# Order of VectorE's work at a batch's boundary in an attention stage between two expert layers

## The diff under test

`center` is split into two functions, one for the maxima of half a group and one for the subtraction of half a group. In the first step behind a finished batch, the calls on VectorE change places: the statistics of the group ahead come before the reciprocals of the key sums; those reciprocals and the masking of the context come behind the head sums; the softening comes ahead of the matrix's scaling by the reciprocals; and the two maxima and two subtractions of the next group, which stood at the start of the second step, now stand between the steps of the matrix. The other engines' programs are the same.

```diff
--- before.py
+++ after.py
@@ -1471,18 +1471,27 @@
             def heads_of(j):
                 return qb[:, j % 2].rearrange("p t (h d) -> p (t h) d", d=DH)
 
+            def head_max(b, j, k):
+
+                part = slice(k * 2 * H, (k + 1) * 2 * H)
+                dve.wait_ge(at.q, 2 * (QUADS * b + j) + k + 1)
+                ch.mark(dve.tensor_reduce(qmax[:, part], by_head(bank[2 + k][:, :]), AX.X, ALU.max))
+
+            def less_max(b, j, k):
+
+                part = slice(k * 2 * H, (k + 1) * 2 * H)
+                ch.wait()
+                wait_for(dve, at.qlo, QUADS * b + j - 1)
+                i = dve.tensor_tensor(heads_of(j)[:, part], by_head(bank[2 + k][:, :]), bc(qmax[:, part], 2, DH), sub)
+                if k == 1:
+                    i.then_inc(at.cent, 1)
+
             def center(b, j):
 
-                q, q3 = QUADS * b + j, heads_of(j)
-                part = [slice(k * 2 * H, (k + 1) * 2 * H) for k in range(2)]
                 for k in range(2):
-                    dve.wait_ge(at.q, 2 * q + k + 1)
-                    ch.mark(dve.tensor_reduce(qmax[:, part[k]], by_head(bank[2 + k][:, :]), AX.X, ALU.max))
-                ch.wait()
-                wait_for(dve, at.qlo, q - 1)
+                    head_max(b, j, k)
                 for k in range(2):
-                    i = dve.tensor_tensor(q3[:, part[k]], by_head(bank[2 + k][:, :]), bc(qmax[:, part[k]], 2, DH), sub)
-                i.then_inc(at.cent, 1)
+                    less_max(b, j, k)
 
             def sum_heads(b, j):
 
@@ -1529,35 +1538,37 @@
 
             def body(b, steps):
                 for j in steps:
-                    far, _, _, now, _, done = quads(b, j)
+                    far, _, turned, now, _, done = quads(b, j)
                     m = b - 1 if in_batches(b - 1) else None
                     chain = m is not None and j == 0
                     last = isinstance(b, int) and b == B - 1
                     first = now and opens(*now)
                     if first:
                         stats(*far)
-                    if now:
+                    if now and not (m is not None and j == 1):
                         center(*now)
                     if last and j == QUADS - 2:
                         first_norm(ch_b, parts_b)
-                    if chain:
-                        m2_sums(m)
                     if far and not first:
                         stats(*far)
-                    if chain:
-                        m2_ctx(m)
                     if done and j == 1:
                         finish(done[0], 0)
                     if now:
                         sum_heads(*now)
                     if chain:
-                        m2_out(m)
-                        m2_top(m)
+                        m2_sums(m)
+                        m2_ctx(m)
                     if now:
                         soften(*now)
                     if chain:
+                        m2_out(m)
+                        head_max(*turned, 0)
+                        m2_top(m)
+                        head_max(*turned, 1)
                         m2_scale(m)
+                        less_max(*turned, 0)
                         m2_lo(m)
+                        less_max(*turned, 1)
                     if last and j == QUADS - 3:
                         dve.wait_ge(at.lo, made(B * QUADS))
                         first_stats(ch_b, parts_b)
```

## What the kernel has to compute

```python
x = x + 0.5 * ffn(layernorm(x))      # 8 experts, top 2
x = x + attn(layernorm(x))           # x is (4, 2048, 256), 16 heads of 16
x = x + 0.5 * ffn(layernorm(x))

# attn:
q = softmax(split_heads(x @ Wq + bq), axis=-1) * s
k = softmax(q, axis=-2) * s          # over the sequence
v = split_heads(x @ Wv + bv)
ctx = einsum('bhnd,bhne->bhde', k, v)
out = einsum('bhnd,bhde->bhne', q, ctx) @ Wo + bo
```

## Baseline

| | before |
|---|---|
| median of 3 runs | 1765.26 us (1761.21 to 1772.0) |
| the profiled execution | 1768.74 us, span 1766.9 us |
| granted TensorE clock, mean | 0.96 |
| TensorE matmul busy | 1588.3 us (90%) |
| VectorE busy | 1113.0 us (63%) |
| ScalarE busy | 842.8 us (48%) |
| GpSimd busy | 746.2 us (42%) |

### Its profile

The page is one execution under the profiler, slowest core; times in us unless marked ns, Lnnn a source line. Parts: engine busy times, 40 slices in busy tenths (PEclk is TensorE's granted clock), DMA queues, the critical chain, the costliest instruction groups (busy, mean ns, idle before and its releaser), DMA issues.

```text
span 1766.9 us, 36158 instructions
## 1 busy us (share of the span) xinstructions
PE 1588.3 (90%) x12981; PEld 1098.7 (62%) x12981; DVE 1113.0 (63%) x2384; ACT 842.8 (48%) x1368; POOL 746.2 (42%) x627
## 2 busy tenths in 40 slices
PE   5669999999999999986899755999999999999997
PEld 4544758575756666564788744484857575666656
DVE  8887475757666665526898887655555554545451
ACT  6644444444434443526775664454434344434352
POOL 7413434344443425037676742343434344342503
PEclk9999999999999999997999856999999999999999
DMA  8754625253343425038786551452534333343402
GB/s 274 264 158 115 131 58 126 54 117 72 93 77 89 83 82 86 10 43 191 158 170 149 184 169 44 118 110 67 113 61 100 66 95 72 89 75 86 84 7 31
DMA packets 277626, 184.31 MB, mean 104 GB/s; under 512 B 176426, under 2 KB 264244, under 8 KB 277556
## 3 DMA queue, kind: packets, MB, share of 16 engines
q1 hardware_dynamic: 246836, 140.76, 29.9%
q0 software_dynamic: 30720, 42.62, 15.5%
HBM read 91.04 MB, written 55.06 MB: 83 GB/s over the span
## 4 chain that ended last, share of the span: by engine, by line
PE 71%; DVE 10%; issue 5%; another core or an unknown queue 5%; ACT 5%; DMA 2%; POOL 2%; DVEq 0%; SPq 0%; ACTq 0%; POOLq 0%
PE bank L1735 41%; PE bank L1747 22%; PE bank L1682 1%; PE bank L1714 1%; ACT xt L797 1%; PE bank L1803 1%; PE bank L1791 1%; DVE unit_buf L1346 1%; DVE am L1044 1%; DVE bank L356 1%; DVE xn L1090 1%; PE bank L1625 1%; DMA w_u<-rows 1%; DVE xn L1224 1%
## 5 line engine op out<-in xcount | busy, mean ns | idle before, releaser
L1346 DVE SCALAR_TENSOR_TENSOR unit_buf<-bank,sc_cur,xn 128x512 f32<-128x512 f32 (+1 forms) x384 | 253.3, 660 | 418.8 <-PE bank L1735 309.5
L1735 PE MATMUL bank<-xT,w_u 128*128 128x512 f16 (+1 forms) x2304 | 481.6, 345 | 19.1 <-DVE unit_buf L1346 15.3
L1735 PE MATMUL bank<-xT,rows 128*128 128x512 f16 (+1 forms) x2304 | 479.2, 344 | 18.4 <-ACT xn L848 14.8
L848 ACT ACTIVATE xn<-bank,sc_cur 128x512 f32<-128x512 f32 (+1 forms) x384 | 236.0, 615 | 449.8 <-PE bank L1735 336.1
L1747 PE MATMUL bank<-w_d,xs 128*128 128x256 f16 x3840 | 425.7, 273 | 0.0
L1747 PEld LDWEIGHTS bank<-w_d,xs 128*128 128x128 f16 x3840 | 376.4, 98 | 48.5 <-issue 1.4
L1735 PEld LDWEIGHTS bank<-xT,w_u 128*128 128x128 f16 x2304 | 225.0, 98 | 214.9 <-DVE unit_buf L1346 17.1
L1735 PEld LDWEIGHTS bank<-xT,rows 128*128 128x128 f16 x2304 | 215.8, 97 | 182.6 <-ACT xn L848 18.1
L495 POOL DMA_INDIRECT gat<-rows_d,id_next x160 | 168.1, 1051 | 266.8 <-issue 200.7
L1352 DVE TENSOR_TENSOR xs<-unit_buf,xs 128x512 f16<-128x512 f32 (+1 forms) x384 | 227.6, 593 | 1.6
L854 ACT ACTIVATE xs<-unit_buf 128x512 f16<-128x512 f32 (+1 forms) x384 | 211.9, 552 | 30.9 <-DVE unit_buf L1346 30.1
(11 more groups left out here) (242 smaller groups left out, 1639.8 us busy)
## 6 DMA issues: line engine op xcount, KB each, us to landing
rows_d<-rows SPq DMA_DIRECT2D x32, 512.0 KB, 4.1
raw_gu<-in_L_ffn_wg SPq DMA_DIRECT2D x16, 1024.0 KB, 6.4
raw_gu<-in_L_ffn_wu SPq DMA_DIRECT2D x16, 1024.0 KB
raw_d<-in_L_ffn_wd SPq DMA_DIRECT2D x16, 1024.0 KB, 5.5
x_d<-xs SPq DMA_DIRECT2D x1, 8192.0 KB, 32.9
out_x<-xs SPq DMA_DIRECT2D x16, 512.0 KB, 3.5
xs<-in_L_attn_x SPq DMA_DIRECT2D x7, 1024.0 KB, 7.3
xs<-x_d SPq DMA_DIRECT2D x6, 1024.0 KB, 6.5
```

The costliest lines, as they stand in the source:

```text
L848: act.activation(act_s[:, u % 2, 0:w], bank[u % 2][:, 0:w], ACT.Silu, scale=sc_cur[:, 3:4]).then_inc(S.s_ready, 1)
L1346: dve.scalar_tensor_tensor(h32[:, u % HB, 0:w], bank[2 + u % 2][:, 0:w], sc_cur[:, 4:5], act_s[:, u % 2, 0:w], mult, mult).then_inc(S.h32_ ...
L1735: mm = pe.matmul(bank[2 * m + u % 2][:, 0:wide(u)], wgu[m][:, w, k, f * P:(f + 1) * P], xT[:, a * KD + k, SPAN[c]], start=(j == 0 and k == ...
```

## Measured

Run time went up by 0.65%.

The kernel after took 1777.36 us (median of 15 runs, 1770.08 to 1791.05) beside 1768.53 us for the kernel before in 15 runs. The ratio is 1.0065, with a 95% interval of 1.0041 to 1.0088: 0.65% slower, or 11.5 us on 1765.26. The two medians by themselves are 8.8 us apart, which is 0.50% and inside that interval.

A forecast was written before the change was run, and what follows sets the result against it. The prediction took TensorE as nearly the limit at three batch boundaries, waiting there for the matrix's chain through VectorE. A loss of 1 to 3 us each, likeliest 2, gave about +6 us on 1765.3: 1771 us, range 1763 to 1778.

The forecast's parts named there:

- The masked context late by 2.1 us: At batch boundaries, masked context behind head sums: output product starts near 862.9 instead of 860.78, TensorE idle.
- The sum of about 6 us: Three batch boundaries: 1 to 3 us lost at each, likeliest 2, so about +6 us on 1765.3.
- The softening ahead of the product's use and the maximum ahead of the scale, together 0.7 us: VectorE at the boundary: softening (1.8 us) outlasts the product's 1.13 us, a maximum precedes the scale: 0.7 us more.
- The filled gaps give part back: Maxima and subtractions fill VectorE's gaps of some 2 us: next group's queries centred about 1 us later rather than 3.
- ScalarE's longer wait for the scale, 2.5 us: ScalarE, ahead of the keys' exponentials, already waited 3.17 us for the scale and waits about 2.5 us longer.
- The way to a faster kernel: VectorE's path behind the boundary sets the pace; exponentials about 1 us earlier, three times: 1762 us; no separate chance given.

## Afterwards

### Why the prediction had the right cause and too small a loss

The forecast was 1771 us, 0.3% slower or about 6 us, from 1 to 3 us at each of three boundaries. Measured was a ratio of 1.0065 (1.0041 to 1.0088), 11.5 us on 1765.26; the median of 1777.36 us lies just inside the stated 1763 to 1778. The direction and the cause were right, the size was about half. Two steps failed: the sum had no term for TensorE's clock, and it counted on filled gaps to give time back.

**The main cause.** At a batch's end VectorE masks the context only behind the head sums, which wait for ScalarE's exponentials. TensorE, nearly the limit of this stage (37.92 us busy of 40.79), waits 2.89 us for it instead of 0.92, and behind that wait its clock falls to 1.2 GHz for up to about 5 us. With this part of the change alone, the three stretches from key sums to key sums took 126.89 us in all, beside 116.06 before and 127.24 after. The delay goes on through ScalarE: its first operation on the batch's matrix waits for the scale, and stood 3.42, 4.19 and 4.35 us later behind the copy of the key products than before, while the three stretches grew by 3.03, 4.00 and 4.15. From there the chain that ended last runs over two more operations of ScalarE, three of GpSimd and a transfer of 6.1 us to TensorE's next query products; at the first boundary it does so in the kernels before and after alike, and those products started 28.62 us after the copy instead of 25.82.

**The masked context late by 2.1 us: right.** The wait grew by 1.97, 2.00 and 2.22 us at the three boundaries. The head sums could indeed not start earlier: they began 2.61 us behind the copy of the key products, as before (2.62 us).

**The sum of about 6 us: near for the waiting, and the term that was missing is the clock.** The forecast took TensorE's matmuls at the durations of before. With 12 matrix products that nothing reads put into the wait, so that the clock stayed at 1.00, the three stretches took 122.79 us: 6.7 us of waiting and of order against the 6 forecast. Without them it was 127.24: the other 4.5 us, on average 1.5 us for each boundary, are the clock. (One trace each; TensorE's matmuls in the stretches took 6.3 us longer after than before, so not all of that reached the end.) That 6.7 comes so near to 6 is in part luck: the forecast took off a gain from filled gaps that did not come. In the trace of after, six query products took 1.48 us behind the wait and 0.82 us once the clock was back. The trace of before held a warning: in the first batch TensorE waited 2.86 us for a transfer, and the same six products behind it took 1.44 us. It reads, from the timeline of the kernel before:

```profile
850.21 1.44 PE L1791 MATMUL bank<-wq,w_u 128*128 128x256 f16 x6 [2.86 <-DMA w_u<-rows]
```

The granted clock was 0.99 from 845.0 to 850.2 us and 0.50 from 850.2 to 853.5. A wait of the new length had its price there. The Trainium skill says, on the page "TensorE: Matmul & The Clock Gate" in "Part 1: The HAM clock gate", that the clock has two levels and falls to the lower one when the engine has been idle; the traces agree, with 1.15 us of work in the 4.7 us ahead of a clock of 0.50, and 1.16 us of work in 2.73 us ahead of one of 1.00. With the masked context put back ahead of the head sums, like waits of 2.2, 2.1 and 2.2 us left the clock at 1.00 in the first and the last stretch and brought it to 0.96 in the second. The page adds that how many matmuls run at the lower level varies with the run. No kernel here was traced twice, so no run shows that count; the mean granted clock did vary, from 0.950 to 0.958 over the 17 recorded runs of the kernel after.

**The softening ahead of the product's use and the maximum ahead of the scale, together 0.7 us: near where the product is late.** With the clock held, VectorE used the output product 1.59 us behind its start instead of 1.25, and the maximum brought the scale's delay up by 0.2 us more: about 0.5 us. Where the product is early the softening costs more. With the masked context back in its place and the softening still ahead, TensorE waited 2.20 us for the maxima instead of 0.25, and the three stretches took 122.37 us, 6.3 more than before.

**The filled gaps give part back: wrong.** The filling did what the forecast said of VectorE: with only the maxima and subtractions moved, the next group's queries were centred 1.2 us earlier behind the copy than before. But the stretches took 117.58 us, 1.5 more than before, and the time ratio was 1.0016 (0.9989 to 1.0042). ScalarE, which takes the centred queries, had waited only 0.50 us for them, and the maximum ahead of the scale held it up for 3.88 instead of 3.17 us, so its next exponentials started 0.13 to 0.15 us later than before. In the kernel after they started 2.84, 3.59 and 3.75 us later, close to what the stretches lost.

**ScalarE's longer wait for the scale, 2.5 us: right at the full clock.** With the clock held it waited 5.61, 5.60 and 5.60 us instead of 3.17, 3.14 and 3.07, so 2.4 to 2.5 longer. In the kernel after it was 6.61, 7.33 and 7.42 us, 3.4 to 4.4 longer, since the slower clock lies in that path as well. The forecast named this wait but did not put it into its sum as the path by which the loss travels. The traces let it be read so: over the three boundaries ScalarE's first operation on the matrix stood 2.2, 6.1, 7.5, 10.7 and 12.0 us later than before with only the maxima moved, with the masked context back in its place, with the clock held, with only the masked context late, and in the kernel after; the stretches grew by 1.5, 6.3, 6.7, 10.8 and 11.2 us. No run delays ScalarE alone, so this is argued from the traces.

**The way to a faster kernel** was that VectorE's path in the step behind the boundary, and not TensorE's wait, sets the pace, and that the filled gaps then gain about 1 us a boundary. The gain did not come, by the run with the maxima and subtractions alone moved. The part of VectorE's path that does count is the one up to the scale, and the filled gaps lie beside it or lengthen it.

What stays open is how much the three stretches, and the clock's share in them, vary from one execution to the next, and the exact division of the 6.7 us. About 6.0 us are the later start of the output product with the clock held (about 4.63 us behind the copy of the key products at each boundary, for 2.73, 2.71 and 2.40 before).

### What to carry to other kernels

On an engine that goes through its program in order, put the short step that a nearly saturated engine waits for ahead of a long one that itself waits for a third engine: here 0.8 us of work stood behind a 2.1 us wait and a 1.23 us reduction. When a change lengthens a wait of TensorE, add the clock to the sum: read in the trace of before what the same matmuls take behind a wait of the new length, and for how long. Filling gaps of an engine is worth something only where that engine's end is what the next one waits for, and for as long as that wait: here ScalarE waited 0.50 us for centred queries that came 1.2 us earlier.

### What the runs showed of the hardware

A wait of TensorE longer by 2.0 to 2.2 us lengthened its stretch by 3.0 to 4.2 us in the kernel after, where TensorE ran at the lower clock for up to about 5 us behind it, and by 2.1 to 2.4 us where the clock was held. The 12 matrix products with no use, placed in the wait, brought back 4.5 of 11.2 us over three boundaries. Even so that kernel was slower than the one before (1.0034, 1.0004 to 1.0064), since they hold the clock and don't shorten the wait.
